# Two gated attention layers on one core: layer 0's rings loaded ahead into shared query slots, up-weight loads moved behind the maximum row, and VectorE's last maximum taken first

**Profile.** The page is one execution under the profiler, slowest core; times in us unless marked ns, Lnnn a source line. Parts: engine busy times, 40 slices in busy tenths (PEclk is TensorE's granted clock), DMA queues, the critical chain, the costliest instruction groups (busy, mean ns, idle before and its releaser), DMA issues. The chain is left out here.

```text
span 2456.7 us, 34483 instructions
## 1 busy us (share of the span) xinstructions
PE 2167.7 (88%) x12476; PEld 1464.7 (60%) x12476; DVE 1384.7 (56%) x2721; ACT 897.7 (37%) x1760; POOL 688.5 (28%) x852
## 2 busy tenths in 40 slices
PE   2389998999988999899988999899998899989998
PEld 1257556575656656575565756657565665657556
DVE  4465555556555664656646556555655466555664
ACT  2242451425423352334524245142442335333451
POOL 2331341323322332213313134132331233222331
PEclk7599998999989999899999999999998999999999
DMA  6723422243312532215232342224331253221522
GB/s 220 254 60 116 126 80 68 69 146 107 93 35 60 176 91 79 60 60 177 70 91 60 112 133 81 63 69 153 101 93 35 60 172 95 79 60 54 179 74 83
DMA packets 108042, 245.15 MB, mean 100 GB/s; under 512 B 17188, under 2 KB 27956, under 8 KB 107676
## 3 DMA queue, kind: packets, MB, share of 16 engines
q1 hardware_dynamic: 93676, 199.46, 26.9%
q0 software_dynamic: 14256, 43.94, 6.0%
HBM read 182.75 MB, written 59.79 MB: 99 GB/s over the span
## 5 line engine op out<-in xcount | busy, mean ns | idle before, releaser
L658 DVE TENSOR_REDUCE nmax<-bank 128x1 f32<-128x512 f32 (+3 forms) x1067 | 660.8, 640 | 402.6 <-PE bank L394 390.8
L341 PE MATMUL bank<-xnT,upring 128*128 128x512 f32 (+1 forms) x2220 | 634.8, 409 | 22.2 <-DMA upring<-up_img 21.3
L569 ACT ACTIVATE probs<-bank 128x512 f32<-128x512 f32 (+1 forms) x864 | 469.5, 559 | 373.7 <-PE bank L417 360.6
L417 PE MATMUL bank<-qring,kring 128*128 128x512 f32 (+1 forms) x1056 | 485.6, 463 | 77.1 <-PEq L1388 25.4
L390 PE MATMUL bank<-kring,qring 127*128 127x512 f32 (+3 forms) x1552 | 475.5, 359 | 52.8 <-DMA kring<-k_img 50.5
L341 PEld LDWEIGHTS bank<-xnT,upring 128*128 128x128 f32 x2220 | 406.7, 196 | 103.5 <-issue 35.3
L390 PEld LDWEIGHTS bank<-kring,qring 127*128 127x128 f32 x1552 | 279.2, 197 | 128.5 <-DMA kring<-k_img 53.8
L494 PE MATMUL bank<-wdown,hbuf 128*128 128x256 f32 x1408 | 341.8, 393 | 0.0
L417 PEld LDWEIGHTS bank<-qring,kring 128*128 128x128 f32 x1056 | 210.2, 200 | 211.0 <-ACT probs L569 98.5
L1372 POOL TENSOR_SCALAR_AFFINE_SELECT probs<-probs 128x512 f32<-128x512 f32 x256 | 162.5, 635 | 513.3 <-ACT probs L569 511.7
L494 PEld LDWEIGHTS bank<-wdown,hbuf 128*128 128x128 f32 x1408 | 267.8, 197 | 34.8 <-issue 1.7
(11 more groups left out here) (119 smaller groups left out, 1565.6 us busy)
## 6 DMA issues: line engine op xcount, KB each, us to landing
upring<-up_img SPq DMA_DIRECT2D x179, 512.0 KB, 3.8
q_img<-probs SPq DMA_DIRECT2D x102, 256.0 KB, 4.0
qring<-q_img SPq DMA_DIRECT2D x256, 64.0 KB, 1.9
kring<-k_img SPq DMA_DIRECT2D x64, 256.0 KB, 3.1
qring<-q_img SPq DMA_DIRECT2D x34, 384.0 KB, 5.2
k_img<-probs SPq DMA_DIRECT2D x48, 256.0 KB, 4.9
up_img<-hbuf POOLq DMA_DIRECT2D x22, 512.0 KB, 4.5
gring<-gate_img POOLq DMA_DIRECT2D x32, 256.0 KB, 3.7
```

What stands on the lines that cost most here:

```text
L341: last = nc.tensor.matmul(out_ap, part_a(a, pa, k), part_b(b, pb, k), start=(n == 0), stop=(n == len(steps) - 1))
L417: nc.tensor.matmul(SC[n % 2][:, 0:heads * w].rearrange("p (g n) -> p g n", g=heads), kring[l][:, s, kt * P:(kt + 1) * P], qring[l][:, s, g ...
L569: nc.scalar.activation(pr, pr if biased else scores, ACT.Exp, scale=scale).then_inc(s_exp, 1)
L658: nc.vector.tensor_reduce(nmax[:, u % 2, g0:g0 + heads, qt], MX[n % 2][:, 0:heads * w].rearrange("p (g n) -> p g n", g=heads), AX.X, ALU.m ...
```

**Starting point.**

| | before |
|---|---|
| time, median of 3 runs | 2450.92 us (2449.07 to 2465.19) |
| the profiled execution's own time | 2460.91 us |
| its span | 2456.7 us |
| TensorE (PE) busy | 2167.7 us, 88% |
| VectorE (DVE) busy | 1384.7 us, 56% |
| ScalarE (ACT) busy | 897.7 us, 37% |
| GpSimd (POOL) busy | 688.5 us, 28% |
| mean granted TensorE clock | 0.951 of full |
| one loop iteration | 292 us |
| layer 0's four units in one iteration | 996 to 1070 us, 74 us |
| PE waiting for the maxima (L400 behind L658), whole span | 53.3 us, 41 times |
| PE scores waiting for the maximum row | 20.1 us, 20 times |

**Task.**

```python
# layer 0: attention of 16 heads of 16 channels, 4 key/value groups, distance bias
q = (x @ Wq.T).reshape(B, S, G, rep, D)
k = (x @ Wk.T).reshape(B, S, G, D)
v = (x @ Wv.T).reshape(B, S, G, D)
bias = alibi_bias(S, H, x.dtype).reshape(G, rep, S, S)   # -slope * sqrt(i - j), -inf above the diagonal
scores = jnp.einsum('bqgrd,bkgd->bgrqk', q, k) * scale + bias
attn = jax.nn.softmax(scores, axis=-1)
o = jnp.einsum('bgrqk,bkgd->bqgrd', attn, v).reshape(B, S, Hd)
s = o @ Wo.T
# layer 0: feed-forward, 1024 hidden channels
hidden = jax.nn.silu(x @ W1.T) * (x @ W3.T)
out = fwht(hidden) @ W2.T
# layer 1: differential attention of 32 heads of 8 channels, and a feed-forward
# of a shared part and 8 routed experts
...
x = x + s * _silu(out)
```

**Change tried.** In layer 0 every unit has a key slot of its own (`k_slot`), and two units share a query slot on different partitions (`q_slot`, `q_rows`: units 0 and 3 in slot 0, units 1 and 2 in slot 1, at rows 0 to 47 and 64 to 111). The keys of a unit stand on the rows of its own queries, and the other rows of its key slot are zero. The rings of units 0, 1 and 2 are loaded at the end of the iteration before (in the setup for the first), that of unit 3 behind the first maximum row. In layer 0 SyncE issues each maximum row, waits until it has landed, and then issues loads of up tiles. VectorE takes the last pack's maximum ahead of the last pack's bias, the gate half of the tile between the packs and the normalisation of the unit before, which all move behind it. The turn of the maxima goes to a bank of the maxima's own pair instead of the bank shared with the turned outputs, and two waits of TensorE change with it. The tile `fo` now lies in the memory of `gring`. Layer 1 keeps its order.

```diff
--- before.py
+++ after.py
@@ -67,6 +67,7 @@
 TILE_AFTER = {0: 1, 1: 3, 2: 5, 3: 7, 4: 14, 5: 15, 6: 16, 7: 17, 8: 18, 9: 19, 10: 20, 11: 21}
 FRONT_TILES = (8, 9, 10, 11, 12, 13)
 UP_SLOTS = 3
+RINGS_AHEAD = (0, 1, 2)
 UP_EARLY = 8
 RMS_STEPS = 17
 
@@ -80,6 +81,18 @@
 
 def layer_of(u):
     return 0 if u < UNITS[0] else 1
+
+
+def q_slot(u):
+    return (0, 1, 1, 0)[u] if u < UNITS[0] else u % 2
+
+
+def k_slot(u):
+    return u if u < UNITS[0] else u % 2
+
+
+def q_rows(u):
+    return 64 * (u // 2)
 
 
 def last_of_layer(u):
@@ -144,9 +157,10 @@
         minus_half = sb("minus_half", [P, 4])
 
         qring = [sb("qring0", [P, 2, G4, T], F32R), sb("qring1", [P, 2, G4, T], F32R)]
-        kring = [sb("kring0", [P, 2, T], F32R), sb("kring1", [P, 2, T], F32R)]
+        kring = [sb("kring0", [P, UNITS[0], T], F32R), sb("kring1", [P, 2, T], F32R)]
         upring = sb("upring", [P, UP_SLOTS, 2, 2, KC, P], F32R)
         gring = sb("gring", [P, 2, T])
+        fo = gring[:].rearrange("p a n -> p (a n)").rearrange("p (t c) -> p t c", t=NT)
         hbuf = sb("hbuf", [P, HT[1], T])
         probs = sb("probs", [P, 2, G4, T])
         slots = probs[:].rearrange("p a g n -> p (a g) n")
@@ -163,7 +177,6 @@
         oT = slots[:, 6:8, :]
         ot = sb("ot", [P, T])
         tb = sb("tb", [P, T])
-        fo = sb("fo", [P, NT, C])
         stats = sb("stats", [P, NT, 6])
         mv = sb("mv", [P, NT, 2])
         rstd = sb("rstd", [P, NT])
@@ -231,7 +244,7 @@
 
         s_mp, s_mr, s_mT = two("max_scores_in_psum"), two("max_reduced"), two("max_transposed")
         s_mc, s_mrow = two("max_copied"), two("max_row_loaded")
-        s_ring = {u: sem(f"ring_of_unit_{u}_loaded") for u in (0, 1)}
+        s_ring = {u: sem(f"ring_of_unit_{u}_loaded") for u in RINGS_AHEAD}
         s_ringn = [sem("ring_even_loaded"), sem("ring_odd_loaded")]
 
         s_sc = sem("scores_in_psum")
@@ -297,33 +310,35 @@
         def ring_load(sp, u):
             l = layer_of(u)
             w = u - U0[l]
-            s = u % 2
-            done = s_ring[u] if u < 2 else s_ringn[s]
+            s, ks = q_slot(u), k_slot(u)
+            done = s_ring[u] if u in RINGS_AHEAD else s_ringn[u % 2]
             if l == 0:
-                if w < 2:
-                    wait_images(sp, 0, 2)
-                sp.dma_start(qring[0][0:48, s, :, :].bitcast(F32),
+                r = q_rows(u)
+                if u in RINGS_AHEAD:
+                    wait_images(sp, 0, 2 if w < 2 else 3)
+                sp.dma_start(qring[0][r:r + 48, s, :, :].bitcast(F32),
                              q_img[0][4 * w:4 * w + 4].rearrange("g r n -> r g n")).then_inc(done, 16)
-                sp.dma_start(kring[0][0:48, s, :].bitcast(F32), k_img[0][w]).then_inc(done, 16)
+                sp.dma_start(kring[0][r:r + 48, ks, :].bitcast(F32), k_img[0][w]).then_inc(done, 16)
             else:
                 wait_images(sp, 1, 2 if w < 4 else 4)
                 for g in range(G4):
                     sp.dma_start(qring[1][32 * g:32 * g + 32, s, g, :].bitcast(F32), q_img[1][4 * w + g]).then_inc(done, 16)
-                sp.dma_start(kring[1][:, s, :].bitcast(F32),
+                sp.dma_start(kring[1][:, ks, :].bitcast(F32),
                              k_img[1][4 * w:4 * w + 4].rearrange("g r n -> (g r) n")).then_inc(done, 16)
 
         def wait_ring(eng, u):
 
             if u == 0:
                 eng.wait_ge(s_ring[0], 32)
-            elif u >= 2:
-                eng.wait_ge(s_ringn[u % 2], 16 * sum(2 if layer_of(i) == 0 else 5 for i in range(2 + u % 2, u + 1, 2)))
+            elif u not in RINGS_AHEAD:
+                first = (4, 3)[u % 2]
+                eng.wait_ge(s_ringn[u % 2], 16 * sum(2 if layer_of(i) == 0 else 5 for i in range(first, u + 1, 2)))
 
         def max_row(sp, u):
             k, n = mx(u)
             sp.wait_ge(s_mc[k], n + 1)
 
-            sp.dma_start(qring[layer_of(u)][MROW:MROW + 1, u % 2, :, :].rearrange("a g (t n) -> a (g t) n", t=NT)
+            sp.dma_start(qring[layer_of(u)][MROW:MROW + 1, q_slot(u), :, :].rearrange("a g (t n) -> a (g t) n", t=NT)
                          .bitcast(F32), mneg[:].bitcast(F32)).then_inc(s_mrow[k], 16)
 
         def up_load(sp, j, done=None):
@@ -378,7 +393,7 @@
                 last.then_inc(s_vp[l], 1)
 
         def pe_max_pack(pe, u, i):
-            l, s = layer_of(u), u % 2
+            l, s, ks = layer_of(u), q_slot(u), k_slot(u)
             k, before = mx(u)
             n = PACKS * before + i
             qt, g0, heads = MAX_PACKS[i]
@@ -388,7 +403,7 @@
             bk = MX[n % 2]
             for g in range(g0, g0 + heads):
                 nc.tensor.matmul(bk[:, (g - g0) * w:(g - g0 + 1) * w], qring[l][0:MROW, s, g, qt * P:(qt + 1) * P],
-                                 kring[l][0:MROW, s, 0:w], start=True, stop=True)
+                                 kring[l][0:MROW, ks, 0:w], start=True, stop=True)
 
             diag = bk[:, 0:heads * w].rearrange("p (g n) -> p g n", g=heads)[:, :, qt * P:w]
             nc.tensor.matmul(diag, ident_bf[:], causal_bf[:, 0:heads, :], start=False, stop=True,
@@ -397,11 +412,11 @@
         def pe_max_turn(pe, u):
             k, n = mx(u)
             pe.wait_ge(s_mr[k], PACKS * (n + 1))
-            nc.tensor.transpose(MISC[0:G4 * NT, 0:P], nmax[:, u % 2].rearrange("p g t -> p (g t)"), ident[:])\
+            nc.tensor.transpose(MX[n % 2][0:G4 * NT, 0:P], nmax[:, u % 2].rearrange("p g t -> p (g t)"), ident[:])\
                 .then_inc(s_mT[k], 1)
 
         def pe_score_pack(pe, u, i):
-            l, s = layer_of(u), u % 2
+            l, s, ks = layer_of(u), q_slot(u), k_slot(u)
             n = PACKS * u + i
             kt, g0, heads = SCORE_PACKS[i]
             w = T - P * kt
@@ -415,7 +430,7 @@
                 pe.wait_ge(s_mrow[1], 16 * u)
 
             nc.tensor.matmul(SC[n % 2][:, 0:heads * w].rearrange("p (g n) -> p g n", g=heads),
-                             kring[l][:, s, kt * P:(kt + 1) * P],
+                             kring[l][:, ks, kt * P:(kt + 1) * P],
                              qring[l][:, s, g0:g0 + heads, kt * P:T], start=True, stop=True).then_inc(s_sc, 1)
 
         def pe_pv(pe, u, kt):
@@ -437,9 +452,7 @@
 
         def pe_out_turn(pe, u):
             pe.wait_ge(s_ot, u + 1)
-            if not last_of_layer(u):
-                pe.wait_ge(s_mc[1], u + 1)
-            else:
+            if u:
                 pe.wait_ge(s_on, u)
             for tt in range(NT):
                 last = nc.tensor.transpose(MISC[:, tt * P:(tt + 1) * P], ot[:, tt * P:(tt + 1) * P], ident[:])
@@ -548,7 +561,7 @@
             act.wait_ge(s_mT[k], n + 1)
             if n:
                 act.wait_ge(s_mrow[1], 16 * n)
-            nc.scalar.copy(mneg[:], MISC[0:G4 * NT, 0:P]).then_inc(s_mc[k], 1)
+            nc.scalar.copy(mneg[:], MX[n % 2][0:G4 * NT, 0:P]).then_inc(s_mc[k], 1)
 
         def act_exps(act, u, i):
             n = PACKS * u + i
@@ -819,21 +832,22 @@
                 sp.wait_ge(s_zero, 1)
                 sp.wait_ge(s_qz, 1)
 
-                for s in (0, 1):
+                for s in range(UNITS[0]):
                     sp.dma_start(kring[0][MROW:MROW + 1, s, :].bitcast(F32), ones_row[0:1, :]).then_inc(s_kones, 16)
                 write_images(sp, 0, range(3))
-                ring_load(sp, 0)
-                ring_load(sp, 1)
+                for u in RINGS_AHEAD:
+                    ring_load(sp, u)
                 for j in range(UP_SLOTS):
                     sp.wait_ge(s_uout[j], 16)
                     up_load(sp, j, s_uppre[j])
                 max_row(sp, 0)
                 wait_images(sp, 0, 3)
-                sp.wait_ge(s_ring[1], 32)
+                for u in RINGS_AHEAD[1:]:
+                    sp.wait_ge(s_ring[u], 32)
                 for j in range(UP_SLOTS):
                     sp.wait_ge(s_uppre[j], 16)
                 sp.wait_ge(s_mrow[0], 16)
-                sp.wait_ge(s_kones, 32)
+                sp.wait_ge(s_kones, 16 * UNITS[0])
 
             @block.gpsimd
             def _(pool):
@@ -1002,9 +1016,9 @@
                 @block.sync
                 def _(sp):
                     def rest_of_unit(u):
-                        for j in (TILE_IN.get(u), TILE_AFTER.get(u)):
-                            if j is not None and UP_SLOTS < j + 2 < J_ALL:
-                                up_load(sp, j + 2)
+                        j = TILE_AFTER[u]
+                        if j + 2 < J_ALL:
+                            up_load(sp, j + 2)
                         if not last_of_layer(u) and not last_of_layer(u + 1):
                             sp.wait_ge(s_sc, PACKS * (u + 1))
                             ring_load(sp, u + 2)
@@ -1012,8 +1026,16 @@
                             max_row(sp, u + 1)
 
                     up_load(sp, UP_SLOTS)
-                    for u in range(UNITS[0]):
-                        rest_of_unit(u)
+                    loads_after_row = {1: (4,), 2: (5, 6), 3: (7, 8)}
```

(23 more changed lines are left out.)

**Effect.** New time over old: 0.9751, so faster.

The changed kernel takes 2396.02 us (median, 2391.47 to 2401.39) where the kernel before, measured beside it, takes 2457.83 us: the ratio is 0.9751, with a 95% interval of 0.9704 to 0.9798. By the two traces an iteration went from a mean of 291.9 us to 282.2 us.

The account below looks back on a forecast made before the run. TensorE was taken to bound the kernel, stopping at layer 0's turns. 2450.9 us less 8 x 6.5 us (4.5 turns, 2.0 clock and row) plus 2 us setup gave 2401 us, between 2382 and 2424.

Parts of the forecast that it names:

- The wait at the turn: Ends of layer 0's units 0, 1 and 2: taking the last maximum before the last bias saves 4.5 of 5.4 us per iteration.
- The ends of units 1 and 2: Behind two of layer 0's turns: clock mostly holds and the maximum row comes sooner, 1.0 us each, 2.0 us per iteration.
- The reason given for the clock: Up matmuls behind layer 0's turns: 4.56 instead of 3.00 us after 1.77 us of idling; without idling the clock should mostly hold.
- if the clock falls all the same: Fallback for layer 0: the clock still falls behind the turns, only the 4.5 us per iteration remain, 2417 us.
- The row's weight: Maximum row's DMA beside ring loads and an up tile: scores waited 1.09 us; counted within 1.0 us per unit end.
- The feared ways to a slower kernel: Up matmuls wait for the gate half, third ring load slows the first: 2 us beyond the 6.5 us gain per iteration, 2467 us.
- The setup: Before the loop: longer setup, 2 us added once.

**Why the prediction was right, and which steps missed.**

The forecast was 2401 us, between 2382 and 2424, and the changed kernel took 2396.02 us.

- **The main cause.** In layer 0 TensorE waited for VectorE's last maximum at three turns of each iteration, 5.4 us, and behind two of the turns it waited for the maximum row's DMA or ran at a low clock. The waits at the turns went (5.2 us saved), the wait for the row at the end of unit 1, or the low clock beside it, went (1.2 us), and the low clock at the end of unit 2 went (0.9 us): together 7.3 of the 7.4 us that layer 0 saves per iteration, 59 us over 8 iterations. With the last maximum and the last bias swapped and nothing else, the kernel took 0.9904 of the time before; with all of the change but VectorE's order it took 0.9914; with both 0.9751. In layer 0 the two alone save 3.3 and 2.5 us per iteration, together 7.4 us, which is 1.6 us more than their sum. The reason is the row: with the swap alone the scores wait 2.5 to 3.1 us for it, behind loads in the same queue.
- **The wait at the turn** was to fall from 5.4 to 0.9 us per iteration, because the last bias (0.88 us) begins only behind the probability product and stood ahead of the maximum. Right in cause, and the gain was undersized: 0.2 us stayed, so some 5.2 us were saved instead of 4.5.
- **The ends of units 1 and 2** were to give 1.0 us each behind the turn, from the clock and the row. The time from the turn to the next score fell from a mean of 5.28 to 4.10 us and from 5.02 to 4.11 us: 1.2 and 0.9 us, the size that was forecast. The forecast took clock and row as one cost for either end; the traces part them. At the end of unit 1 the row was the limit whichever way the clock went: the scores came 5.0 to 5.3 us behind the turn where the clock held and they waited for the row, and 5.4 us where it fell, so the low clock hid behind the row there. At the end of unit 2 the row was never waited for, and the low clock was the whole cost, 5.4 us against 3.8.
- **The reason given for the clock missed.** I put the low clock down to the 1.8 us of idling at the turn, and gave "if the clock falls all the same" as the way to 2417 us. With VectorE's order put back and the rings ahead, TensorE idled 1.68 to 1.82 us at the turns in all but one case, and the twelve up matmuls behind them took 3.0 us, not 4.6, behind 23 of 24 turns. A wait of that length does not lower the clock by itself. The forecast that depended on it held all the same: without the waits the clock stayed up behind all 24 turns, also under the old loads with only the maximum and the bias swapped. Longer waits were followed by a low clock: 0.61 of full behind 3.0 us of waiting for the row, 0.55 behind 3.0 us of waiting for keys. The Trainium skill, "TensorE: Matmul & The Clock Gate", section "What's actually happening", says that TensorE is throttled by default and that its activity releases the throttle; the rows with the long waits agree, and none here settles why 1.8 us was followed by the low clock in one kernel and not in the other. During those waits the DMA engines were busy for 0.70 to 1.05 of the time in the kernel before and idle in the other, but at the end of unit 0 before they were as busy and the clock held.
- **The row's weight was not seen.** The turn's gain was booked in full whatever the row did: the turn alone was to bring the kernel to 2417 us. With VectorE's order changed and the loads as before it took 2422.35 us, ratio 0.9872, near that number but in another way: the whole wait at the turns went, and the scores then waited 2.7 to 3.2 us for the row at the end of unit 1 in every iteration, up from 0 to 1.4 us. With the loads as before, at the end of unit 1, the row lands 6.9 to 7.6 us behind the issue of the ring's queries ahead of it and 0.1 to 0.2 us behind the ring's keys, whether it is issued 2.7 or 1.0 us behind the queries (8 iterations each of the kernel before and of the two kernels with the maximum first). With the rings ahead it lands in 1.8 us, and behind an up tile in 2.5 us.
- **The feared ways to a slower kernel** did not show. The first was that the up matmuls wait for the gate half behind the maximum: they took 3.18 us, and with gate half and normalisation put back between the packs 3.36 us, at an unchanged ratio of 0.9755. The second was that the third ring load slows the first at the iteration's end: the stretch from layer 1's units to the next iteration took 50.94 us, and 52.42 us before. (The 2467 us of that case leave out the 2 us of longer setup.)
- **The setup** was to take 2 us more and took 4.9 us by the two traces. The first maxima's matmul waited 26.8 us for the keys instead of 24.0, and the three up tiles were first issued at 56.6 instead of 49.1 us. In the other traces the setup took 120.0 to 123.4 us with three rings loaded ahead and 117.2 to 120.0 us with two, so the extra is 3.9 us by the means of four kernels each, and it varies by some 3 us. The change adds a larger memset, two more rows of ones and the third ring in front of the tiles; which of them counts was not tried.
- **Outside layer 0** I forecast nothing, and the profiled executions differ by 2.3 us per iteration, 18 us in all. The kernels with the rings ahead spend 216.0 to 218.1 us per iteration there and those with two slots 217.7 to 218.9; the gain is not located, and part of it is the spread of executions, since the profiled one of before took 2460.91 us against a median of 2457.83 and that of after 2391.47 against 2396.02.

The sum forecast a saving of 50 us, a ratio of 0.980; the measured ratio of 0.9751 is 61 us. The forecast time came within 5 us partly because the kernel before, measured beside the changed one, took 2457.83 us and not 2450.92. Of the missing 11 us layer 0 gives 7.4 (8 x 7.43 us against 8 x 6.5), of which the turns are 5.6 (8 x 0.7 us); the setup takes 2.9 back, and the rest lies outside layer 0, where its cause is open.

**What to carry to other kernels.**

When a wait on an engine is removed, ask what the released chain meets next: here the turn came 1.8 us earlier, and a DMA of 8 KB behind 480 KB of ring loads and a tile of 512 KB in the same queue took it back, so that one cheap swap and one costly rearrangement were worth 1% each and 2.5% together. A small transfer on the critical path should find the queue empty, and bulk loads belong where nothing waits behind them; putting them behind the small transfer only moves the wait, if they are needed soon themselves. Before a low clock is put down to an idle stretch, look for the same stretch with the clock held.

**What the runs showed of the hardware.**

- A row of 16 x 128 values landed 1.8 us after its issue on a free queue, 2.5 us behind a tile of 512 KB issued 1.3 us earlier, and 6.3 us with a tile and two ring loads (384 KB of queries and 96 KB of keys) just ahead of it, where it landed 0.2 us behind the keys.
- TensorE idling 1.68 to 1.82 us was followed by the full clock behind 23 of 24 turns in one kernel, while in the kernel before, with idle times of 1.68 to 2.15 us, the low one followed 10 of 24: none of 8 at 1.68 us, 4 of 8 at 1.77 us, 6 of 8 at 1.89 to 2.15 us. The DMA share during the waits was 0.00 or 0.01 in the first and 0.70 to 1.05 in the second, and it was highest, 0.98 to 1.05, at the 1.68 us waits, behind which the clock held. The condition stays open.
- Waits of 2.5 to 3.2 us for the row were followed by slower matmuls in all 16 cases of the two kernels with the maximum first and the old loads: from the first to the third score behind them 1.9 to 3.2 us passed, and 1.75 us where there was no wait. With the rings issued behind the row, waits of 2.3 to 3.3 us for the keys were followed by slower matmuls in 14 of 16 cases, and waits of 2.5 and 2.6 us by none.
